# First attention of a two-attention block: value parts side by side, heads closed in groups of four

## The edit

The high and the low part of a head's values now stand next to each other, 32 columns of the same 128, so one product of the probabilities with them gives both, in different rows of the bank; a head has four value products, and the product of low by low, left out before, is part of them. A bank holds four heads instead of eight, so there are three groups. The output projection takes both rows of a channel with the same weight, from a second copy of the weights in which each row stands twice (twelve more transfers), and the queries are projected by products of their own, which start the same banks, instead of being added to the heads on VectorE. The last head's transposes, its copy and its subtraction go in two halves, in two banks. The second score goes right after the first, ahead of the transposes of the values; the selections for heads 4 to 7, for heads 8 to 11 and the relative products of the second group move, and so do the copies that belong to them. Two of the warming products go. GpSimd zeroes half as many columns, all of them early.

```diff
...
...
 HT = HID // 128
-VCOLS = 2 * TT * HEADS0 * 128
-ZERO_EARLY = 4096
-N_ZERO = ZERO_EARLY // 1024 + (VCOLS - ZERO_EARLY) // 256
+N_ZERO = TT * HEADS0 * 128 // 1024
+QUADS = HEADS0 // 4
 PIECE = 256
...
...
         VP = TT * HEADS0 * 128
-        pT0 = parts[:, 2 * VP:2 * VP + 4 * TT * TOK].rearrange("p (a b t n) -> p a b t n", a=2, b=2, t=TT)
+        pT0 = parts[:, VP:VP + 4 * TT * TOK].rearrange("p (a b t n) -> p a b t n", a=2, b=2, t=TT)
         pT1 = parts[:, :].rearrange("p (a t h b q) -> p a t h b q", a=2, t=TT, h=HEADS1, b=NB)
...
-        def values_of(part, jt, h):
-            at = part * VP + (jt * HEADS0 + h) * 128
+        def values_of(jt, h):
+            at = (jt * HEADS0 + h) * 128
             return parts[:, at:at + 128]
-        def value_columns(part, jt, g):
-            at = part * VP + (jt * HEADS0 + g * G0) * 128
-            return parts[:, at:at + GH[g] * (128 + HD0)].rearrange("p (h x) -> p h x", x=128 + HD0)[:, :, 0:HD0]
+        def value_columns(part, jt, t):
+            at = (jt * HEADS0 + 4 * t) * 128 + HD0 * part
+            return parts[:, at:at + 4 * (128 + 2 * HD0)].rearrange("p (h x) -> p h x", x=128 + 2 * HD0)[:, :, 0:HD0]
...
...
         rsum0, rrec0 = sb("rsum0", 128, TT, HEADS0), sb("rrec0", 128, TT, HEADS0)
-        oT0, oT1 = late[:, 0:TOK], late[0:64, TOK:2 * TOK]
+        oT = [late[:, 0:TOK], late[:, TOK:2 * TOK], ubuf[:, TOK:2 * TOK]]
+        q_rows = [q0[:, :], q1v1[0:64, :]]
         rrep = late[:, 2 * TOK:3 * TOK].rearrange("p (t c) -> p t c", t=TT)
-        rrow = [late[:, 3 * TOK:4 * TOK], ubuf[0:64, 0:TOK]]
+        rrow = [late[:, 3 * TOK:4 * TOK], ubuf[:, 0:TOK], late[:, 3 * TOK:4 * TOK]]
         x2 = late_tokens(4 * TOK, CH)
...
...
         TILE_BANK = [1, 2, 3, 4, 5]
-        SCORE_BANK, PT_BANK, O0_BANK, ROW_BANK = [3, 4, 5], [6, 7], [1, 0], 5
-        PROJ_BANK = [2, 6]
+        SCORE_BANK, PT_BANK, O0_BANK, ROW_BANK = [3, 4, 5], [6, 7], [1, 5, 0], [2, 2, 6]
+        PROJ_BANK = [2, 3]
+
+        def last_transposed(jt):
+            return bank[(PT_BANK[1], SCORE_BANK[1])[jt]][:, 0:TOK]
+
         U_BANK, V_BANK = [6, 0, 7], 2
...
...
             sp.dma_start(wp[:, :, :], wp_d).then_inc(ld["wp"], 16)
+            for t in range(QUADS):
+                for r in range(4):
+                    at = (HD0 * (4 * (t % 2) + r) * 2 + t // 2) * CH
+                    twice = bass.AP(wp_d.tensor, at, [[0, 2], [2 * CH, HD0], [1, CH]])
+                    sp.dma_start(wp_twice[32 * r:32 * (r + 1), t, :], twice).then_inc(ld["wp_twice"], 16)
             sp.dma_start(w1cat[:, :, :], w1cat_d).then_inc(ld["w1cat"], 16)
...
...
-            zero_values(0, ZERO_EARLY, 1024)
+            zero_values(0, VP, 1024)
             pool.wait_ge(ld["cst0"], 16)
...
...
                 pool.tensor_scalar(kscale[g][:, :], cols[0:CONV_M[T], c:c + 2], float(HD0) ** -0.5, 1.0, ALU.mult, ALU.mult).then_inc(S["kscale_done"], 1)
-            zero_values(ZERO_EARLY, 2 * VP, 256)
             pool.tensor_scalar(rcbm[:, :], one_of_head, cols[:, C_RCB:C_RCB + 1], 1.0,
...
...
-            def deviation(n, T):
+            def logarithm(n, T):
                 act.wait_ge(S["var_done"], n + 1)
...
                                bias=eps[0:CONV_M[T], :]).then_inc(S["log_done"], 1)
+
+            def inverse_root(n, T):
                 act.wait_ge(S["log_done"], n + 1)
                 act.activation(rstd[T][:, :], lvar[T][:, :], ACT.Exp, scale=-0.5).then_inc(S["rstd_done"], 1)
+
+            def deviation(n, T):
+                logarithm(n, T)
+                inverse_root(n, T)
...
...
             deviation(2, 2)
-            deviation(3, 3)
+            logarithm(3, 3)
             act.wait_ge(S["kscale_done"], 2)
...
...
             high_queries(0)
-            rel_products(1)
+            inverse_root(3, 3)
             high_keys(0)
-            act.wait_ge(S["ksel_ps"], 2)
-            high_queries(1)
-            high_keys(1)
             square(4, 4)
             affine(v0, 3, 3, "v_done")
+            rel_products(1)
             def high_values():
...
                 for jt in range(TT):
-                    for g in range(2):
-                        src = bank[V_BANK][:, jt * CH + 128 * g:jt * CH + 128 * g + GH[g] * HD0].rearrange("p (h d) -> p h d", d=HD0)
-                        act.activation(value_columns(0, jt, g), src, ACT.Copy).then_inc(S["vhi_done"], 1)
+                    for t in range(QUADS):
+                        src = bank[V_BANK][:, jt * CH + 4 * HD0 * t:jt * CH + 4 * HD0 * (t + 1)].rearrange("p (h d) -> p h d", d=HD0)
+                        act.activation(value_columns(0, jt, t), src, ACT.Copy).then_inc(S["vhi_done"], 1)
...
...
-            def sum_rows(g):
-                n = GH[g] * HD0
-                act.wait_ge(S["rrow_ps"], g + 1)
-                act.activation(rrow[g][0:n, :], bank[ROW_BANK][0:n, g * TOK:(g + 1) * TOK], ACT.Copy).then_inc(S["rrow_done"], 1)
+            def sum_rows(t):
+                act.wait_ge(S["rrow_ps"], t + 1)
+                if t == 2:
+                    act.wait_ge(S["oT_done"], 1)
+                act.activation(rrow[t][:, :], bank[ROW_BANK[t]][:, 0:TOK], ACT.Copy).then_inc(S["rrow_done"], 1)
...
                 probabilities0(h, 0)
+                if h == 1:
+                    act.wait_ge(S["qsel_ps"], 2)
+                    act.wait_ge(S["ksel_ps"], 2)
+                    high_queries(1)
+                    high_keys(1)
                 if h == 2:
...
...
                     high_queries(2)
+                if h in (7, 11):
+                    sum_rows((h - 7) // 4)
                 if h >= 1:
...
                     high_values()
-                if h == G0 + 2:
-                    sum_rows(0)
-            high_transposed0(HEADS0 - 1)
-            sum_rows(1)
+            for jt in range(TT):
+                act.wait_ge(S["pT_ps"], HEADS0 - 1 + jt + 1)
+                if jt == 0:
+                    act.wait_ge(S["o_done"], HEADS0 - 2)
+                act.activation(pT0[:, 1, 0, jt, :], last_transposed(jt), ACT.Copy).then_inc(S["pThi_done"], 1)
+            sum_rows(2)
...
...
             convolve(4, 8)
+            low_queries(0)
             normalise(3, 3, 3)
-            low_queries(0)
             low_keys(0)
...
...
-            def reciprocal_sums(g):
-                dve.wait_ge(S["p_done"], TT * (G0, HEADS0)[g])
-                heads = slice(G0 * g, G0 * g + GH[g])
+            def reciprocal_sums(t):
+                dve.wait_ge(S["p_done"], TT * 4 * (t + 1))
+                heads = slice(4 * t, 4 * (t + 1))
                 dve.reciprocal(rrec0[:, :, heads], rsum0[:, :, heads]).then_inc(S["rrec_done"], 1)
-                dve.wait_ge(S["rrec_done"], g + 1)
-                if g == 1:
-                    dve.wait_ge(S["rrow_ps"], 1)
-                dve.tensor_copy(rrep[:, :, 0:GH[g] * HD0].rearrange("p t (h d) -> p t h d", d=HD0),
-                                rrec0[:, :, heads].unsqueeze(3).broadcast_to([128, TT, GH[g], HD0])).then_inc(S["rrep_done"], 1)
-
-            def finish_heads(g):
-                n = GH[g] * HD0
-                dve.wait_ge(S["o_done"], (G0, HEADS0)[g])
-                dve.wait_ge(S["rrow_done"], g + 1)
-                dve.tensor_tensor((oT0, oT1)[g][:, :], bank[O0_BANK[g]][0:n, 0:TOK], rrow[g][0:n, :], ALU.mult).then_inc(S["on_done"], 1)
-                dve.wait_ge(S["on_done"], g + 1)
-                dve.tensor_tensor((oT0, oT1)[g][:, :], (oT0, oT1)[g][:, :], (q0, q1v1)[g][0:n, :], ALU.add).then_inc(S["oT_done"], 1)
+                dve.wait_ge(S["rrec_done"], t + 1)
+                if t:
+                    dve.wait_ge(S["rrow_ps"], t)
+                dve.tensor_copy(rrep[:, :, :].rearrange("p t (h d) -> p t h d", d=2 * HD0),
+                                rrec0[:, :, heads].unsqueeze(3).broadcast_to([128, TT, 4, 2 * HD0])).then_inc(S["rrep_done"], 1)
+
+            def finish_heads(t):
+                dve.wait_ge(S["o_done"], 4 * (t + 1))
+                dve.wait_ge(S["rrow_done"], t + 1)
+                dve.tensor_tensor(oT[t], bank[O0_BANK[t]][:, 0:TOK], rrow[t], ALU.mult).then_inc(S["oT_done"], 1)
...
...
             def low_values():
-                dve.wait_ge(S["vhi_done"], 2 * TT)
+                dve.wait_ge(S["vhi_done"], QUADS * TT)
                 for jt in range(TT):
-                    for g in range(2):
-                        src = bank[V_BANK][:, jt * CH + 128 * g:jt * CH + 128 * g + GH[g] * HD0].rearrange("p (h d) -> p h d", d=HD0)
-                        dve.tensor_tensor(value_columns(1, jt, g), src, value_columns(0, jt, g).bitcast(fp32), ALU.subtract).then_inc(S["vlo_done"], 1)
+                    for t in range(QUADS):
+                        src = bank[V_BANK][:, jt * CH + 4 * HD0 * t:jt * CH + 4 * HD0 * (t + 1)].rearrange("p (h d) -> p h d", d=HD0)
+                        dve.tensor_tensor(value_columns(1, jt, t), src, value_columns(0, jt, t).bitcast(fp32), ALU.subtract).then_inc(S["vlo_done"], 1)
```

(129 more changed lines are left out.)

## What the kernel has to compute

```python
attn = jnp.einsum('bqc,bkc->bqk', qf * scale, kf)
attn = attn.reshape(B * nh, H, W, H, W) + rel_h[:, :, :, :, None] + rel_w[:, :, :, None, :]
attn = jax.nn.softmax(attn.reshape(B * nh, H * W, H * W), axis=-1)
o = attn @ vf
o = o.reshape(B * nh, H, W, hd) + ori_q          # nh = 12 heads of hd = 16, H = W = 16
o = o.reshape(B, nh, H, W, hd).transpose(0, 2, 3, 1, 4).reshape(B, H, W, nh * hd)
return o @ w_proj.T + b_proj
```

## The kernel as it stood

| what | value |
|---|---|
| device time, median of 2 runs | 169.3 us (167.25 and 171.35) |
| the profiled execution | 166.36 us, span 164.6 us |
| granted TensorE clock over the span | 1.00 |

### Profiler output for the unedited kernel

One profiled execution on the slowest core, in us unless ns is written; L12 is line 12 of the kernel. 1 busy time (PEld: TensorE's weight loads), 2 busy tenths in 40 slices (PEclk: granted clock), 3 DMA queues, 4 the chain that ended last, 5 costly groups with the idle time before them and its releaser, 6 DMA issues.

```text
span 164.6 us, 2969 instructions
## 1 busy us (share of the span) xinstructions
PE 156.3 (95%) x1006; PEld 135.9 (83%) x1006; DVE 112.0 (68%) x281; ACT 95.3 (58%) x224; POOL 101.0 (61%) x165
## 2 busy tenths in 40 slices
PE   7698999999999999899999999999999999999992
PEld 5386476578788887786998897999999999999992
DVE  0639695658786785796577735569988678586842
ACT  3341718769777777591888744195765756644200
POOL 8699601767747596998456395018996789670000
PEclk9999999999999999999999999999999999999999
DMA  5990032004980000050400000017568765300001
GB/s 145 280 281 0 0 123 68 33 33 108 326 346 2 0 0 0 5 191 2 143 2 4 2 0 0 4 25 312 191 173 261 238 172 182 136 0 0 6 0 48
DMA packets 6478, 15.81 MB, mean 96 GB/s; under 512 B 1784, under 2 KB 3776, under 8 KB 6464
## 3 DMA queue, kind: packets, MB, share of 16 engines
q1 hardware_dynamic: 6176, 15.18, 29.1%
q10 hardware_dynamic: 288, 0.45, 0.8%
HBM read 14.62 MB, written 0.96 MB: 95 GB/s over the span
## 4 chain that ended last, share of the span: by engine, by line
PE 84%; DVE 8%; ACT 3%; DMA 2%; issue 1%; ACTq 0%
PE bank L1336 18%; PE bank L1356 11%; PE bank L1118 6%; PE bank L1357 5%; PE bank L997 5%; PE bank L1225 4%; DVE acc L681 4%; PE bank L1106 3%; PE bank L1091 3%; PE bank L1232 2%; PE bank L1258 2%; PE bank L1030 2%; DMA xT<-in_xT 2%; PE bank L1194 2%; PE bank L1054 2%; PE bank L1048 2%
## 5 line engine op out<-in xcount | busy, mean ns | idle before, releaser
L371 POOL TENSOR_TENSOR wsplit<-wraw,wsplit 128x256 fp32r<-128x256 f32 (+2 forms) x58 | 46.6, 835 | 18.8 <-ACT wsplit L447 17.2
L1336 PE MATMUL bank<-xparts,wsplit 128*128 128x256 f32 x192 | 29.4, 283 | 0.1
L347 POOL TENSOR_TENSOR attn<-relt 128x256 f32<-128x256 f32 x24 | 18.7, 806 | 16.7 <-DMA relt<-rel_products 8.8
L1356 PE MATMUL bank<-wsplit,parts 128*128 128x384 f32 x96 | 28.0, 360 | 0.0
L447 ACT ACTIVATE wsplit<-wraw 128x1536 fp32r<-128x1536 f32 (+1 forms) x16 | 21.1, 1327 | 10.0 <-PE bank L1357 7.7
L1336 PEld LDWEIGHTS bank<-xparts,wsplit 128*128 128x128 f32 x192 | 26.2, 189 | 0.3 <-issue 0.2
L1357 PE MATMUL bank<-wsplit,parts 128*128 128x192 f32 x96 | 24.1, 251 | 0.0
L631 ACT ACTIVATE parts<-bank 128x512 fp32r<-128x512 f32 x24 | 14.3, 598 | 11.4 <-PE bank L1336 11.4
L916 DVE SCALAR_TENSOR_TENSOR parts<-bank,parts 128x512 fp32r<-128x512 f32 x24 | 15.7, 682 | 4.3 <-ACT parts L631 4.2
L968 DVE SCALAR_TENSOR_TENSOR x<-bank,tokw,x 128x192 f32<-128x192 f32 x30 | 12.5, 417 | 8.7 <-PE bank L1357 8.1
L1357 PEld LDWEIGHTS bank<-wsplit,parts 128*128 128x128 f32 x96 | 18.4, 191 | 0.0
(11 more groups left out here) (198 smaller groups left out, 324.4 us busy)
## 6 DMA issues: line engine op xcount, KB each, us to landing
wraw<-in_wexp SPq DMA_DIRECT2D x8, 768.0 KB, 5.6
wraw<-in_wexp SPq DMA_DIRECT2D x8, 576.0 KB, 3.9
cst<-in_cst SPq DMA_DIRECT2D x1, 544.0 KB, 7.7
rel_products<-ubuf SPq DMA_DIRECT2D x2, 248.0 KB, 2.0
wqkv<-in_wqkv SPq DMA_DIRECT2D x1, 432.0 KB, 5.8
cst<-in_cst ACTq DMA_DIRECT2D x1, 376.5 KB, 4.6
w1cat<-in_w1cat SPq DMA_DIRECT2D x1, 336.0 KB, 7.0
wout<-in_wout SPq DMA_DIRECT2D x1, 288.0 KB, 3.2
```

The costliest lines, as they stand in the source:

```text
L347: pool.tensor_tensor(bias0[:, h % 2, it, :].rearrange("p (a b) -> p a b", a=IMG), rh, rw, ALU.add).then_inc(S["bias_done"], 1)
L371: pool.tensor_tensor(w[:, 1, c:d], wraw[0:p, e % 2, c:d], w[:, 0, c:d].bitcast(fp32), ALU.subtract).then_inc(S[done], 1)
L1336: last = mm(halves(UP_BANK[u % 4], TOK)[:, i, :], wt, x[:, :], start=(n == 0), stop=(n == len(terms) - 1))
L1356: mm(y, h_hi[:, e % 2, hh, t], w[:, :, c], start=(hh == 0), stop=False)
```

## Forecast, written ahead of the run

The prediction took TensorE to set the pace of the first attention; 3.2 (loop) + 1.0 (start) + 1.2 (close) - 0.9 (added products) = 4.5 us less, from 169.3 to 164.7 us, range 161.8 to 167.6 us.

## Measured

About level: a run takes 0.43% more time than it did.

| what | before | after |
|---|---|---|
| median | 167.27 us (42 runs) | 167.65 us (43 runs) |
| ratio to the kernel before | 1 | 1.0043, 95% interval 1.0026 to 1.0060 |
| the profiled execution | 166.36 us, span 164.6 us | 168.13 us, span 166.3 us |

The change made the kernel 0.43% slower, about 0.7 us, where 4.5 us less had been forecast. (The 169.3 us that the forecast set out from was the median of two runs. The ratios here compare undisturbed executions alone, so they aren't quotients of the medians.)

The account below looks back on a forecast made before the run.

Parts of the forecast that it names:

- the loop: First attention, per head: four value products instead of six save 0.31 us, counted as 0.27, over twelve heads 3.2 us.
- the start: Start of the attention: two warming products go, the larger 0.63 us, and the second score moves earlier; 1.0 us less.
- the close: End of the attention: one VectorE operation and two of four projection products leave, last split halved; about 1.2 us less.
- what the added products cost: Four query projections, two output products and two row transposes more, partly in waiting time: 0.9 us back.
- That TensorE sets the pace: First attention: only TensorE's own work between heads, 2.01 us a head; the loop would come to about 1.7 us.
- The way out that the forecast named: ScalarE and GpSimd hold the loop near 2 us, added products eat other gains; about 169 us (within 2%: 0.27).
- The query projections: Ahead of the last transposes: four query projections come in at 0.22 us each, part of the 0.9 us back.
- That what follows shifts whole: After the first attention: what follows hangs on its tokens, TensorE holds 84% of the chain, so it shifts nearly whole.

## Afterwards

### Why the prediction was wrong

**Main cause.** The forecast was 4.5 us less, 164.7 us (from 169.3; from the 167.3 us of the 42 runs the same sum gives 162.8), and the kernel came out 0.7 us slower. The change moved work on TensorE, which sets the time of the first attention, from cheap products to dear ones. From the first head's score to the last head's the kernel gained 1.92 us, the value products' doing. Behind it the stretch to the end of the projections grew from 7.15 to 9.36 us, 2.21 more. 1.52 of these are the separate projections of the queries (without them alone the stretch was 7.84 us and the kernel 1.5 us faster in the timed runs), and 0.69 the rest of the new close: the third group of heads and its projection, over what the shorter end gave. (With the queries projected, but the second group's projection put behind the last value products, 0.65 us of the stretch went.) That makes 0.3 us more where 4.5 less were forecast, and the difference is spread over all four terms: 1.3 us in the loop, 1.0 at the start, 1.3 at the close, and 1.2 in what the added products cost, 2.07 us up to the last transposes in place of 0.9.

**That TensorE sets the pace** held. In the kernel before with only the two value products gone a steady head took the same 1.78 us as in the kernel after, and the 1.6 us that ScalarE and GpSimd need didn't hold it. The way out that the forecast named, these two engines holding the loop near 2 us, isn't what happened; that the added products eat the gain, which it named with it, is.

**The loop: forecast 3.2 us, got 1.9.** A third of 0.92 us was to go per head, trimmed to 0.27 over twelve heads. But six products take 0.91 us and four 0.67, so each of the two that went was worth 0.12 us, not 0.15: worked out from these two, each product behind the first costs 0.12 us and the first 0.31. That is 0.23 a head, as the loop measured. And it counted in fewer than twelve: the kernel before with four products gained 1.85 us to the last score and only 0.07 behind it, because there VectorE's split and its two operations on the first group held the chain.

**The start: forecast 1.0 us, got nothing.** Two warming products fewer, one of them taken to be that of 0.63 us behind the first score, and an earlier second score were to help. But that product stayed, at 33.28 us in the kernel after. Those that went are one of 0.43 us ahead of the first score, where the time to the first score stayed the same (12.61 and 12.65 us from the first normalisation), and the third head's, whose place a selection of 0.67 us took. From the first score (31.11, 32.62) to the first value products (38.02, 39.52) it is 6.91 us before and 6.90 after: TensorE's queue holds the same products there in another order. The second head's exponentials, which on ScalarE stand behind the copies of the values and of the queries and keys of heads 4 to 7, ended when this queue came to its transposes, just before 38.19, so neither would have let them start sooner alone.

**The query projections: forecast 0.22 us each, measured 0.53.** This price was the furthest off. In the profile before, the row of the last output projection, 0.89 us and "x4", was read as four products. It is two: the code issues two per group, and an fp32 product makes two rows. So the row's own price is 0.44 us each. The rest of the way to 0.53 isn't explained: output projections of 192 columns too took 0.33 us each where they stood in the middle of the queue (0.65 for two). The 0.9 us forecast for everything added was used up by the four query projections at 0.22, so the two output products and the row transposes of the third group stood in it at nothing. Measured, the queries alone were 2.12 us on the chain, of which 0.6 filled waiting time. Checking the count of a row against the loop in the code would have shown it before any run.

**The close: forecast 1.2 us less, got 0.14 more.** From the last head's transposes (58.47, 60.13) to the end of the projections it is 4.41 us before and 4.55 after. The addition on VectorE did leave (0.45 us). But no projection product left the end: the row of 0.89 us was one group's two products, and it is there after the change as before. And the last split was halved, but the last value products didn't wait for it in the kernel before, where TensorE worked without a gap up to them (58.47 to 60.93), and they don't after: they wait for TensorE, which first does the projections of two groups, 0.65 us each, while the split has ended at 61.71 and the value products begin at 62.71. With the second of the two behind the last value products the stretch from the first score to the end was 0.65 us shorter, and the kernel came level with the kernel before (1.0001, 0.9972 to 1.0030). The forecast halved a wait that wasn't the last to end.

**That what follows shifts whole** was right, within 0.1 us, only there was nothing to hand on.

**What stays open.** Of the 0.7 us, 0.3 are accounted for inside the attention; what the other 0.4 are isn't shown. In the profiled pair another 0.5 lie in the convolution ahead of it, where a GpSimd addition stretched one VectorE operation to 1.67 us (1.10 in the kernel before). Moving it made the kernel before faster (0.9958, 0.9926 to 0.9989) and put the kernel after at 1.0030 and 0.9996. But the same stretch varied from 7.57 to 8.14 us among kernels with the change and from 7.56 to 7.79 among those without, and with the addition moved in both kernels the one with the change was still 0.4 to 0.7% slower. So that the change made this worse isn't shown. What the twelve new transfers and the shorter zeroing cost wasn't tried alone. Nor is it known whether the change has a part in the early warming products, the same in both kernels, which took 2.91 us and not 1.54 in four of five profiles with the change and in one of three without.

### What to carry to other kernels

Price a product by its type and by the count in the code: here one fp32 product of 192 columns took 0.33 us as an output projection and 0.53 as a query projection, as much as two or three fp32r products of 256 (0.17 us each in a group of four), so replacing an addition of 0.45 us on VectorE by four of them was a loss even before its place in the queue counted. Where one engine sets the time, what is put into its queue ahead of the last step counts nearly in full (1.5 of 2.1 us here), and a wait that is shortened elsewhere counts for nothing until it is the last to end. What doesn't depend on the last step goes behind the product that the next engine is waiting for.

### What the runs showed of the hardware

- An addition on GpSimd from SBUF (128x384, 0.99 us) stretched a 0.50 us operation of VectorE with two SBUF operands to 1.67 us, or to 1.10, 1.27 and 1.36 us where they met at another moment, and each time the operation ended 0.3 us after the addition; with the addition elsewhere all twelve of this stretch were 0.5 us.
- One fp32 product of 192 columns makes two rows. Two of them took 0.65 us as an output projection in the middle of TensorE's queue, and four query projections, on 128 and on 64 rows in turn, 2.12. Before each of the query projections the loading of weights stood for 0.23 us in which it waited for nothing that the profile shows; whether that is the reason wasn't tried.
- The same six rows of warming products early in the kernel took 1.54 us in three profiles and 2.91 in five, with kernels of both kinds in each, while the granted clock read 1.00 throughout. In the profiled pair that is most of the 0.96 us by which the convolution began later, more than the effect measured here. Two profiles should be compared stage by stage for that reason, not by their spans. The Trainium skill, page "TensorE: Matmul & The Clock Gate", section "What's actually happening", knows two clocks for TensorE, 1.2 and 2.4 GHz, and says that the point of change varies from run to run; lengths of 0.26 and 0.49 us, nearly one to two, agree with it, but the granted clock of the rows doesn't show a change.
